# Two transfers per sequence for the row neighbours of a stencil, and the adapter's down projection on the unmixed x

## The chip, the cores and the metric

The kernel runs on one core of one Trainium2 chip. The metric is the device time of one execution in microseconds. Three executions of the kernel before took 927.98, 929.03 and 930.13 us, a median of 929.03.

## The reference

There are 32 sequences of 128 tokens with 512 features. Four stages follow each other, each added to its input:

```python
x = x + L0(x)   # scores = tanh(x W1 + b1) v; masked softmax over tokens (prefix, postfix or cloze); p x / count
x = x + L1(x)   # z = relu(x Wd[prof] + bd); y = x + z Wu[prof] + bu; layer norm of y, gain, bias
x = x + L2(x)   # zX*lap_x(x) + zY*lap_y(x) + zR*x*(1-x); lap_x over features, lap_y over tokens, reflect at the ends
x = x + L3(x)   # h = gelu(x W1 + b1), 2048 wide; [h W2 + b2, h We[expert] + be]
```

The Laplacian over tokens is, for a row p of the 128, `x[p-1] - 2 x[p] + x[p+1]`, where row -1 is row 1 and row 128 is row 126. The weights of L1 and the last 128 columns of L3 are chosen per sequence.

## The kernel before, in words

Tokens lie on the 128 partitions. Two sequences form a pair; 16 pairs are worked through. The last stage (L3, here "the MLP") of pair p runs in the same loop step as the first three stages (the "front") of pair p + 1. A step has 16 slots, one for each 128 of the 2048 hidden features; in slot t, PE runs `mlp_in(p, t)` (12 matmuls of 256 columns), then the pieces of the front that the table STEADY puts in this slot (`front_piece`), then `mlp_out(p, t - 1)` (6 matmuls of 512 columns). All MLP products are made of three products of rounded parts: a value is split into a rounded part (`_hi`, made by ACT or DVE) and a rest (`_lo`, made by DVE). In each slot ACT computes the gelu, and DVE makes `h_hi` (line 687) and `h_lo` (line 689), for which the outward product of the slot waits.

Each engine has its own program, written out in slot order; nothing is reordered. An engine that waits at one of its pieces of the front holds back its part of the MLP behind it. The DMA queue is SP's: every transfer is issued by SP in the order of its program, and a wait there holds back all later transfers. Semaphores tie the engines together; `need(engine, sem, n)` is a wait.

The first pair's front runs alone, before any MLP, by the table OPENING (26 slots; the "opening"), while the MLP's weights are loaded and split. Step 0 splits the rest of the weights. Steps 1 to 14 are alike (the "steady steps"). Step 15 has no front.

The front of one sequence, in order: scores and softmax (`hid`, `score`); `pt`, the probabilities are transposed; `pool`, the mix over tokens in three split products, scaled and added to x by DVE (line 719, `x1`); `turn`, x1 is transposed (lines 831 to 834); `down`, the adapter's down projection of x1 with 4 matmuls in full f32 (line 902; each shows as two records); `up` in three split products; the norm; `x2` (DVE, line 748). Then the stencil: POOL adds the feature neighbours (line 467), DVE makes the nonlinear term (line 756), and `lap` multiplies the split x2 with a constant 128 x 128 matrix that holds the Laplacian over tokens, two matmuls (lines 921 and 923). DVE adds both (lines 761 and 765), which makes `x3`. At the end of the step PE transposes x3 (`turn_x3`).

Of the kernel before, what the change touches and what calls it, by code (L numbers as in the profile page):

```python
# [51 lines left out]
OPENING = dict(pen=0, hid=0, score=1, split_x=(0, 1), pt=(1, 3), pool=(1, 5), turn=(4, 7), down=(6, 7),  # L52
               up=(6, 10), norm=(10, 11), x2=(11, 11), hi2=(11, 13), lo2=(13, 13), lap=(14, 15),
# [29 lines left out]
def build(nc, x, xT, pt, prof, zXYR, expert, l0_w1, cols_src, dw, db, uw, ub, lng, lnb,  # L83
          w1, w2, b2, we, be, out):
    with ExitStack() as ctx:
# [13 lines left out]
        shapes = dict(w1=[P, DC, HID], w2e=[P, HC, W2C], l0_w1=[P, DC, P], xT=[P, DC * TOK])  # L99
        with ExitStack() as loaded:  # L100
            w1_raw, w2e_raw, l0_w1_raw, xT_raw = (loaded.enter_context(nc.sbuf_tensor(f"{n}_raw", shape, F32))
                                                  for n, shape in shapes.items())
        w1_lo, w2e_lo, l0_w1_lo, xT_lo = (sb(f"{n}_lo", shape, F32R) for n, shape in shapes.items())
        w1_hi, w2e_hi, l0_w1_hi = (sb(f"{n}_hi", shapes[n], F32R) for n in ("w1", "w2e", "l0_w1"))
        res = sb("res", [P, 2, D])
# [8 lines left out]
        x1T_v = xT_raw[:, :].rearrange("p (j c n) -> p j c n", j=2, c=DC)  # L114
        xT_lo = xT_lo[:, :].rearrange("p (c n) -> p c n", c=DC)
# [4 lines left out]
        xT_hi = scratch[0][:, :].rearrange("p (c n) -> p c n", c=DC)  # L120
# [30 lines left out]
        lap = sb("lap", [P, P], F32R)  # L151
# [25 lines left out]
        small = psum("small", [P, 4, P])  # L177
# [39 lines left out]
        x1T_done, x1T_made = sem("x1T_done"), sem("x1T_made")  # L217
# [8 lines left out]
        v_made, lap_done, x3_made = sem("v_made"), sem("lap_done"), sem("x3_made")  # L226
# [11 lines left out]
        def _(sp):  # L238
# [3 lines left out]
            def load_xT(s):  # L242
                need(sp, down_done, 2 * s)
                sp.dma_start(xT_v, xT[:, bass.ds(s * TOK, TOK)].rearrange("(c p) n -> p c n", p=P)).then_inc(xT_in, 16)

            def load_x(s):
                for j in range(2):
                    need(sp, wide_lo_made[j], 3 * s)
                need(sp, u_made, 2 * s)
                need(sp, nb_made, 2 * s)  # L250
                sp.dma_start(xt[:, :, :], x[bass.ds(2 * s, 2)].rearrange("j p n -> p j n")).then_inc(x_in, 16)

            def load_down(e, j, k):
                need(sp, z_made, 0 if isinstance(k, int) and k == 1 else k)
                sp.dma_start(adapter(k)[0], dw[bass.ds(e, 1)].rearrange("a (c p) n -> p (a c) n", p=P)).then_inc(dw_in[j], 16)
                sp.dma_start(db_sb[:, j:j + 1], db[bass.ds(e, 1)].rearrange("a (p o) -> p (a o)", o=1)).then_inc(dw_in[j], 16)
# [56 lines left out]
            def step(p, front, mlp):  # L313
# [13 lines left out]
                for t in range(HC if mlp else OPENING_SLOTS):  # L327
# [12 lines left out]
                    if front and mlp and t == at["load_up"][0]:  # L340
                        load_up(e1, 1, 3 * s + 2)
# [6 lines left out]
                    if more and t == at["load_up"][1]:  # L348
                        load_up(e2, 0, 3 * s + 2)
# [24 lines left out]
            es_first = [index(1, j) for j in range(2)]  # L374
            load_biases(e_first, 0, 0)
            load_down(e_first, 0, 0)
# [22 lines left out]
        def _(pool):  # L399
# [6 lines left out]
            lap_raw = ya[:, 0, 0:P]  # L406
            fill(lap_raw, 0.0)
            fill(half[:, :], -0.5)
            pool.wait_ge(masks_made, 5)
# [24 lines left out]
            def step(p, front, mlp):  # L434
# [3 lines left out]
                for t in range(HC if mlp else OPENING_SLOTS):  # L438
# [10 lines left out]
                    for j in range(2 if front else 0):  # L449
# [31 lines left out]
        def _(act):  # L481
# [9 lines left out]
            def step(p, front, mlp):  # L491
# [4 lines left out]
                for t in range(HC if mlp else OPENING_SLOTS):  # L496
# [6 lines left out]
                    if front and t == at["hid"]:  # L503
                        need(act, hid_done, s + 1)
                        need(act, sc_done, s)
                        act.activation(th[:, :], sc[:, 0, :], ACT.Tanh, bias=l0_b1_sb[:, 0:1]).then_inc(th_made, 1)
# [5 lines left out]
                    for j in range(2 if front else 0):  # L512
                        k = 2 * s + j
                        if t == at["split_x"][j]:

                            need(act, x_in, 16 * (s + 1))
                            need(act, lap_done, k - 1)
                            act.copy(wide_hi[j], xt[:, j, :]).then_inc(wide_hi_made[j], 1)  # L518
                        if t == at["pt"][j]:

                            if j == 0:
                                need(act, up_done, k)
# [474 lines left out]
```

## Time and profile before

| what | us |
|---|---|
| median of three executions | 929.03 |
| span of the profiled execution | 928.2 |
| fastest and slowest of the three | 927.98, 930.13 |
| PE busy | 887.6 |
| DVE busy | 692.9 |
| ACT busy | 406.3 |
| POOL busy | 226.6 |

The span runs from the first to the last instruction of the profiled execution. No time of its own is given for that execution; the median of the three is 0.8 us above its span. PE is TensorE, PEld its weight loads, DVE VectorE, ACT ScalarE, POOL GpSimd, SP SyncE with the DMA queue. Matmul records overlap, so the cost of one in a row is the distance between two starts, not its duration. DMA share is the mean busy share of the core's 16 DMA engines in a stretch.

### The profile page before, as it was taken

To read this page: it belongs to the slowest core of one execution; us is meant where nothing else is said; L and a number is where in the kernel's file an instruction comes from. 1 tells how busy PE (TensorE), PEld (TensorE's weight loads), DVE (VectorE), ACT (ScalarE), POOL (GpSimd) and SP (SyncE) were. 2 spreads that over 40 slices of the span, in tenths; PEclk is the share of its full clock that TensorE was granted. 3 is DMA by queue.
4 is the path that set the end of the run, shared out by engine and by line. 5 is a ranking of instruction groups with operands and counts; after the bars stand their busy time and mean duration, and the time that the engine had idled before them with its cause. 6 is when DMAs were issued, how large, how long until landed. Compare 5 with 4: busy or idle time off the path is not lost.

```text
span 928.2 us, 18778 instructions
## 1 busy us (share of the span) xinstructions
PE 887.6 (96%) x5624; PEld 799.2 (86%) x5624; DVE 692.9 (75%) x1514; ACT 406.3 (44%) x824; POOL 226.6 (24%) x226
## 2 busy tenths in 40 slices
PE   5198899999999999999999999999999999999998
PEld 3087799999989999999999999999999999999987
DVE  5879868779586876958687696877769687776833
ACT  3455454434445443444544345354534535353321
POOL 2727222131312213131221303122120312212110
PEclk8679999999999999999999999999999999999999
DMA  7927425244352533524252343426335342623100
GB/s 221 316 69 207 129 81 161 89 114 146 85 158 75 157 96 105 156 85 157 69 164 93 100 156 92 147 73 167 94 93 161 96 140 80 158 96 93 59 19 23
DMA packets 139144, 110.92 MB, mean 120 GB/s; under 512 B 13556, under 2 KB 114548, under 8 KB 139124
## 3 DMA queue, kind: packets, MB, share of 16 engines
q1 hardware_dynamic: 139124, 110.69, 40.8%
q8 instruction: 8, 0.13, 0.1%
q14 instruction: 12, 0.10, 0.0%
HBM read 102.26 MB, written 8.39 MB: 119 GB/s over the span
## 4 chain that ended last, share of the span: by engine, by line
PE 89%; DVE 4%; issue 2%; SPq 2%; DMA 1%; POOL 1%; ACT 1%; DVEq 0%; POOLq 0%
PE h_ps L808 38%; PE acc L825 36%; PE small L902 3%; PE sc L860 2%; PE turn L833 2%; PE wide L842 1%; PE wide L840 1%; PE wide L844 1%; PE wide L923 1%; PE wide L921 1%; PE wide L833 1%; PE sc L875 1%; DMA w2e_raw<-in_we 1%; DVE w_lo L626 1%; DMA w2e_raw<-in_ub 1%
## 5 line engine op out<-in xcount | busy, mean ns | idle before, releaser
L500 ACT ACTIVATE h_ps<-h_ps,cols 128x256 f32<-128x256 f32 x256 | 114.7, 448 | 430.0 <-PE h_ps L808 429.8
L687 DVE CAST h_hi<-h_ps 128x256 fp32r<-128x256 f32 x256 | 108.6, 424 | 183.9 <-ACT h_ps L500 178.6
L825 PE MATMUL acc<-w2e_hi,h_hi 128*128 128x512 f32 x512 | 212.5, 415 | 0.1
L825 PE MATMUL acc<-w2e_lo,h_hi 128*128 128x512 f32 x512 | 201.3, 393 | 0.0
L825 PE MATMUL acc<-w2e_hi,h_lo 128*128 128x512 f32 x512 | 200.7, 392 | 0.0
L808 PEld LDWEIGHTS h_ps<-x3T_hi,w_hi 128*128 128x128 f32 x1024 | 156.7, 190 | 21.1 <-DVE w_lo L626 1.1
L808 PE MATMUL h_ps<-x3T_lo,w_hi 128*128 128x256 f32 x1024 | 165.3, 284 | 0.0
L808 PE MATMUL h_ps<-x3T_hi,w_lo 128*128 128x256 f32 x1024 | 165.1, 284 | 0.0
L808 PE MATMUL h_ps<-x3T_hi,w_hi 128*128 128x256 f32 x1024 | 164.3, 283 | 0.8 <-DVE w_lo L626 0.8
L808 PEld LDWEIGHTS h_ps<-x3T_lo,w_hi 128*128 128x128 f32 x1024 | 141.8, 192 | 0.0
L808 PEld LDWEIGHTS h_ps<-x3T_hi,w_lo 128*128 128x128 f32 x1024 | 141.6, 192 | 0.0
L825 PEld LDWEIGHTS acc<-w2e_hi,h_lo 128*128 128x128 f32 x512 | 96.3, 188 | 22.3
L689 DVE TENSOR_TENSOR h_lo<-h_ps,h_hi 128x256 fp32r<-128x256 f32 x256 | 108.7, 424 | 8.8
L825 PEld LDWEIGHTS acc<-w2e_hi,h_hi 128*128 128x128 f32 x512 | 96.7, 189 | 16.1 <-DVE h_lo L689 0.5
L825 PEld LDWEIGHTS acc<-w2e_lo,h_hi 128*128 128x128 f32 x512 | 96.9, 189 | 14.5
L456 POOL TENSOR_TENSOR ya<-xt,ub_sb 128x512 f32<-128x512 f32 x31 | 49.5, 1596 | 194.9 <-DVE xt L719 194.9
L447 POOL TENSOR_TENSOR res<-x,b_sb 128x384 f32<-128x384 f32 x32 | 38.8, 1211 | 234.4 <-DMA out_x<-res 234.4
L639 DVE TENSOR_TENSOR w2e_lo<-w2e_raw,w2e_hi 128x512 fp32r<-128x512 f32 x120 | 83.1, 692 | 2.1 <-ACT w2e_hi L489 1.9
L489 ACT CAST w2e_hi<-w2e_raw 128x512 fp32r<-128x512 f32 x120 | 73.5, 612 | 0.0
L467 POOL TENSOR_TENSOR ya<-xt 128x510 f32<-128x510 f32 x32 | 33.2, 1036 | 159.9 <-DVE xt L748 159.9
L631 DVE TENSOR_TENSOR scratch<-xt,scratch 128x512 fp32r<-128x512 f32 x64 | 46.9, 732 | 3.6 <-ACT scratch L518 3.6
L461 POOL TENSOR_TENSOR x<-xt,lnb_sb 128x512 f32<-128x512 f32 x31 | 40.8, 1316 | 0.0
(135 smaller groups left out, 1132.0 us busy)
## 6 DMA issues: line engine op xcount, KB each, us to landing
w2e_raw<-in_we SPq DMA_DIRECT2D x256, 128.0 KB, 2.4
xt<-in_x SPq DMA_DIRECT2D x16, 512.0 KB, 3.5
out_x<-res SPq DMA_DIRECT2D x32, 256.0 KB, 2.1
ub_sb<-in_ub SPq DMA_DIRECT2D x31, 256.0 KB, 4.0
lnb_sb<-in_lnb SPq DMA_DIRECT2D x31, 256.0 KB, 5.4
dw_sb<-in_dw SPq DMA_DIRECT2D x31, 256.0 KB, 3.4
uw_sb<-in_uw SPq DMA_DIRECT2D x31, 256.0 KB, 4.9
lng_sb<-in_lng SPq DMA_DIRECT2D x31, 256.0 KB, 3.9
```

Source lines behind the costliest of these rows:

```text
L447: pool.tensor_tensor(res[:, j, 0:SH], x3[:, j, 0:SH], b2_sb[:, :], ALU.add).then_inc(res_made, 1)
L456: pool.tensor_tensor(ya[:, j, :], xt[:, j, :], tables(k)[0], ALU.add).then_inc(xb_made, 1)
L461: pool.tensor_tensor(x3[:, j, :], xt[:, j, :], tables(k)[1], ALU.add).then_inc(xb_made, 1)
L467: pool.tensor_tensor(ya[:, j, 1:D - 1], xt[:, j, 0:D - 2], xt[:, j, 2:D], ALU.add).then_inc(nb_made, 1)
L489: act.copy(experts_of(w2e_hi, c), experts_of(w2e_raw, c)).then_inc(e_hi_made, 1)
L500: act.activation(h_slot(t), h_slot(t), ACT.Gelu, bias=b1_sb[:, t:t + 1]).then_inc(gelu_made, 1)
L631: dve.tensor_tensor(wide_lo[j], source, wide_hi[j].bitcast(F32), ALU.subtract).then_inc(wide_lo_made[j], 1)
L639: dve.tensor_tensor(experts_of(w2e_lo, c), experts_of(w2e_raw, c), experts_of(w2e_hi, c).bitcast(F32), ALU.subtract).then_inc(e_lo_made, 1)
L687: dve.tensor_copy(h_hi[:, t % 2, :], h_slot(t)).then_inc(h_hi_made, 1)
L689: dve.tensor_tensor(h_lo[:, t % 2, :], h_slot(t), h_hi[:, t % 2, :].bitcast(F32), ALU.subtract).then_inc(h_lo_made, 1)
L808: last = pe.matmul(h_slot(t), w[:, c, t * P:(t + 1) * P], v[:, c, :], start=(c == 0 and i == 0), stop=(c == DC - 1 and i == 2))
L825: last = pe.matmul(acc[j][:, :], v[:, t % 2, j * P:(j + 1) * P], w[:, t, cols], start=(t == 0 and i == 0), stop=(t == HC - 1 and i == 2))
```

## The change

**Stencil.** The matrix `lap`, its two matmuls and the split of x2 for them are gone. SP copies x2 inside SBUF: `above[j]` gets each row's upper neighbour, `below[j]` its lower one. Each is one transfer of 127 rows of 2 KB and one of the single reflected row. POOL adds the two into `xt` (a new wait for the transfers and for three earlier steps of DVE and POOL), and DVE's last mix (line 761 in the new file) waits for that. The centre term -2 zY goes into the table `qb`.

**Adapter.** The softmax is scaled on DVE and the identity added to it (stage `soft`), so that `pool` gives x1 at once. The down projection is applied to x first: U = x Wd, 4 matmuls (stage `u`), and one matmul (stage `z`) multiplies U with the transposed probabilities. The transposes of x1 (`turn`) are gone. ACT copies x1 out of PSUM in place of DVE. `xT_lo` now lies in the scratch buffers, which `above` and `below` also use.

**Order.** All pieces of the front move to earlier slots; x2 of the two sequences is made in slots 7 and 10, before in 9 and 11. The transfers for `down` move ahead.

```diff
@@ schedule (slot of each stage, for the first and second sequence of a pair) @@
-STEADY = dict(pen=0, hid=0, score=1, split_x=(3, 5), pt=(3, 5), pool=(4, 6), turn=(5, 7), down=(6, 8),
-              up=(7, 9), norm=(8, 10), x2=(9, 11), hi2=(10, 12), lo2=(11, 13), lap=(12, 14), split_xT=15,
-              load_bias=(5, 9), load_down=(6, 8), load_up=(6, 9), load_gain=(8, 11), load_xT=9, load_x=13)
+STEADY = dict(pen=0, hid=0, score=1, split_x=(1, 3), soft=2, u=(2, 5), pt=(3, 6), pool=(4, 7), z=(4, 7), up=(5, 8),
+              norm=(6, 9), x2=(7, 10), hi2=(8, 11), lo2=(9, 12), mix=(10, 13), split_xT=15,
+              load_bias=(5, 9), load_down=(3, 7), load_up=(5, 8), load_gain=(7, 10), load_xT=9, load_x=14)
+        above, below = ([a[:, i * D:(i + 1) * D].bitcast(F32) for a in scratch] for i in range(2))
+        xT_hi, xT_lo = (a[:, :].rearrange("p (c n) -> p c n", c=DC) for a in scratch)
@@ SP @@
+            def shift_rows(s, j):
+
+                need(sp, x2_made, 2 * s + j + 1)
+                for dst, to, src in ((above[j], slice(1, P), slice(0, P - 1)), (above[j], slice(0, 1), slice(1, 2)),
+                                     (below[j], slice(0, P - 1), slice(1, P)), (below[j], slice(P - 1, P), slice(P - 2, P - 1))):
+                    sp.dma_start(dst[to, :], xt[src, j, :]).then_inc(shifted[j], 16)
             def load_x(s):
-                for j in range(2):
-                    need(sp, wide_lo_made[j], 3 * s)
-                need(sp, u_made, 2 * s)
-                need(sp, nb_made, 2 * s)
+                need(sp, x3_made, 2 * s)
+                    for j in range(2 if front else 0):
+                        if t == at["x2"][j]:
+                            shift_rows(s, j)
@@ POOL @@
+                        if t == at["lo2"][j]:
+                            need(pool, shifted[j], 64 * (s + 1))
+                            need(pool, u_made, k + 1)
+                            need(pool, nb_made, k + 1)
+                            need(pool, edge_made, k + 1)
+                            pool.tensor_tensor(xt[:, j, :], above[j], below[j], ALU.add).then_inc(rows_made, 1)
@@ ACT @@
+                        if t == at["u"][j]:
+
+                            need(act, u_done, k + 1)
+                            need(act, sc_done, s + 1)
+                            act.copy(th[:, j * P:(j + 1) * P], turn[:, 0, :]).then_inc(u_copied, 1)
-                        if t == at["turn"][j]:
-                            need(act, x1T_done, k + 1)
-                            act.copy(x1T_v[:, j, :, :], turn[:, :, :]).then_inc(x1T_made, 1)
+                            need(act, wide_lo_made[j], 2 * s + 1)
+                            act.copy(xt[:, j, :], wide_of(j, mlp)).then_inc(x1_made, 1)
-                            act.copy(wide_hi[j], xt[:, j, :]).then_inc(wide_hi_made[j], 1)
                     if mlp and more and t == at["split_xT"]:
 
-                        need(act, lap_done, 2 * s + 1)
+                        need(act, rows_made, 2 * s + 2)
@@ DVE @@
+                    if front and t == at["soft"]:
...
+                        for j in range(2):
+                            dve.scalar_tensor_tensor(prob[:, j, :], prob[:, j, :], rden[:, j:j + 1], ident[:, :],
+                                                     ALU.mult, ALU.add).then_inc(soft_made, 1)
-                            dve.scalar_tensor_tensor(xt[:, j, :], wide_of(j, mlp), rden[:, j:j + 1], xt[:, j, :],
-                                                     ALU.mult, ALU.add).then_inc(x1_made, 1)
-                            split_wide_lo(xt[:, j, :], j, 3 * s + 2)
-                            need(dve, lap_done, k + 1)
-                            dve.scalar_tensor_tensor(x3[:, j, :], wide_of(j, mlp), zy[:, bass.ds(k, 1)], x3[:, j, :],
+                            need(dve, rows_made, k + 1)
+                            dve.scalar_tensor_tensor(x3[:, j, :], xt[:, j, :], zy[:, bass.ds(k, 1)], x3[:, j, :],
@@ PE @@
+                    if t == at["u"][j]:
...
+                        for c in range(DC):
+                            last = pe.matmul(turn[:, 0, :], xT_v[:, c, j * P:(j + 1) * P], adapter(k)[0][:, c, :],
+                                             start=(c == 0), stop=(c == DC - 1))
-                        transposes(turn, xt[:, j, :], x1T_done)
-                        for c in range(DC):
-                            last = pe.matmul(small[:, 1, :], adapter(k)[0][:, c, :], x1T_v[:, j, c, :], start=(c == 0),
-                                             stop=(c == DC - 1))
+                    if t == at["z"][j]:
+                        need(pe, at_made, k + 1)
+                        need(pe, u_copied, k + 1)
+                        need(pe, side_lo_made, 4 * s + 2 * j)
+                        pe.matmul(sc[:, 0, 0:P], th[:, j * P:(j + 1) * P], prob[:, j, :], start=True, stop=True).then_inc(down_done, 1)
-                        pe.matmul(wide_of(j, mlp), lap[:, :], wide_hi[j], start=True, stop=False)
-                        need(pe, wide_lo_made[j], 3 * s + 3)
-                        pe.matmul(wide_of(j, mlp), lap[:, :], wide_lo[j], start=False, stop=True).then_inc(lap_done, 1)
```

On SP's queue, in the steady step around slots 7 and 8, before. The names are those of the tiles; `in_` is device memory:

```order
L298 DMA w2e_raw<-in_we 128x2x128
L277 DMA lng_sb<-in_lng 128x512 [waits scaled_made]
L255 ISA [waits z_made]
L255 DMA dw_sb<-in_dw 128x4x128
L256 ISA
L256 DMA db_sb<-in_db 128x1
L304 REGISTER_ALU
L298 ISA [waits out_done]
L298 DMA w2e_raw<-in_we 128x2x128
```

The same place with the change:

```order
L283 DMA lng_sb<-in_lng 128x512 [waits scaled_made]
L260 ISA [waits u_done]
L260 DMA dw_sb<-in_dw 128x4x128
L262 ISA [waits z_made]
L262 DMA db_sb<-in_db 128x1
L252 DMA scratch<-xt 127x512 [waits x2_made]
L252 DMA scratch<-xt 1x16x32
L252 DMA scratch<-xt 127x512
L252 DMA scratch<-xt 1x16x32
L265 DMA uw_sb<-in_uw 128x512 [waits wide_lo_made1]
L310 REGISTER_ALU
L304 ISA [waits out_done]
```

Four transfers that wait for x2 of the first sequence (`x2_made`) now stand ahead of the up weights and of the next expert weights. The same four stand again after the bias and gain loads of slots 9 and 10, for the second sequence. A transfer of one row is issued as 16 pieces of 32 elements, one of 127 rows is issued whole.

On DVE, in the steady step where x2 of the second sequence is made and the first sequence is mixed, before:

```order
L631 TENSOR_TENSOR scratch<-xt,scratch 128x512 [waits wide_hi_made0]
L756 TENSOR_TENSOR x<-x,xt 128x512 [waits q_made]
L80 REGISTER_ALU [waits scaled_made]
L748 TENSOR_TENSOR xt<-ya,x 128x512 [waits x1T_done,xb_made]
L751 TENSOR_SCALAR ya<-xt 128x2 [waits x2_made]
L684 REGISTER_ALU
L687 CAST h_hi<-h_ps 128x256 [waits out_done,gelu_made]
L689 TENSOR_TENSOR h_lo<-h_ps,h_hi 128x256 [waits h_hi_made]
L761 REGISTER_ALU [waits nb_made,edge_made,u_made]
L761 SCALAR_TENSOR_TENSOR x<-ya,zxyr,x 128x512
L765 REGISTER_ALU [waits lap_done,v_made]
L765 SCALAR_TENSOR_TENSOR x<-wide,zxyr,x 128x512
```

The same place with the change:

```order
L687 CAST h_hi<-h_ps 128x256 [waits out_done,gelu_made]
L689 TENSOR_TENSOR h_lo<-h_ps,h_hi 128x256 [waits h_hi_made]
L757 REGISTER_ALU [waits nb_made,edge_made,u_made]
L757 SCALAR_TENSOR_TENSOR x<-ya,zxyr,x 128x512
L761 REGISTER_ALU [waits rows_made,v_made]
L761 SCALAR_TENSOR_TENSOR x<-xt,zxyr,x 128x512
L80 REGISTER_ALU [waits scaled_made]
L745 TENSOR_TENSOR xt<-ya,x 128x512 [waits xb_made]
L748 TENSOR_SCALAR ya<-xt 128x2 [waits x2_made]
L638 REGISTER_ALU
L639 TENSOR_TENSOR w2e_lo<-w2e_raw,w2e_hi 128x2x2x128 [waits e_hi_made]
L684 REGISTER_ALU
```

The split of x2 (line 631) is gone. The last mix of the first sequence now waits for `rows_made`, POOL's sum of the shifted rows, and x2 of the second sequence, which before stood ahead of the mixes of the first, now stands behind them.

## Rows read from the trace of the kernel before

**Rows 1.** Page: busy time and share of the span of each engine.
```profile
PE 887.6 (96%) x5624; PEld 799.2 (86%) x5624; DVE 692.9 (75%) x1514; ACT 406.3 (44%) x824; POOL 226.6 (24%) x226
```
**Rows 2.** Page: chain that ended last, shares of the span by engine.
```profile
PE 89%; DVE 4%; issue 2%; SPq 2%; DMA 1%; POOL 1%; ACT 1%; DVEq 0%; POOLq 0%
```
**Rows 3.** Windows: PE, PEld, DVE, ACT, POOL busy (count), PEclk, DMA share, GB/s.
```profile
400.00:800.00 400.00, 400.00 (x2590) 363.58 (x2589) 303.22 (x681) 179.72 (x369) 91.05 (x89) 1.00 0.40 117
```
**Rows 4.** Timeline of PE (start, us, line): where steps 0, 1, 15 begin.
```profile
49.92 1.19 PE L808 MATMUL h_ps<-x3T_hi,w_hi 128*128 128x256 f32 x4 [0.77 <-DVE w_lo L626]
51.76 1.10 PE L808 MATMUL h_ps<-x3T_lo,w_hi 128*128 128x256 f32 x4
...
117.06 0.63 PE L808 MATMUL h_ps<-x3T_hi,w_hi 128*128 128x256 f32 x4
...
878.93 0.65 PE L808 MATMUL h_ps<-x3T_hi,w_hi 128*128 128x256 f32 x4
```
**Rows 5.** Timeline of PE in one steady step: adapter, turn and stencil products.
```profile
409.35 1.06 PE L902 MATMUL small<-xT_raw,dw_sb 128*128 128x128 f32 x8
410.17 0.47 PE L840 MATMUL wide<-scratch,side_hi 128*128 128x512 f32 x1
...
414.45 0.60 PE L833 MATMUL turn<-ident,xt 128*128 128x128 f32 x4
414.81 0.48 PE L825 MATMUL acc<-w2e_hi,h_hi 128*128 128x512 f32 x1
...
430.56 0.40 PE L921 MATMUL wide<-scratch,lap 128*128 128x512 f32 x1
431.03 0.40 PE L825 MATMUL acc<-w2e_hi,h_hi 128*128 128x512 f32 x1
```
**Rows 6.** Timeline of a steady step, slots 2 and 3: ACT and PE.
```profile
398.05 0.45 ACT L500 ACTIVATE h_ps<-h_ps,cols 128x256 f32<-128x256 f32 x1
399.54 0.27 PE L883 MATMUL small<-ident,prob 128*128 128x128 f32 x1
```
**Rows 7.** Page: issue of the stores, KB each, us to landing.
```profile
out_x<-res SPq DMA_DIRECT2D x32, 256.0 KB, 2.1
```
**Rows 8.** Windows as in rows 3: load of x; stretch of loads.
```profile
438.20:439.40 1.20, 1.20 (x10) 1.12 (x10) 1.07 (x3) 0.00 (x0) 0.00 (x0) 1.00 1.00 381
80.00:93.00 13.00, 10.86 (x66) 9.34 (x67) 12.40 (x21) 6.58 (x13) 8.85 (x6) 1.00 0.98 283
```
**Rows 9.** DMA view, 436.5 to 441 us, same load, 40 slices.
```profile
GB/s 0 0 0 0 0 0 0 0 0 0 0 0 91 127 127 455 273 400 309 364 455 346 455 364 455 255 164 18 0 27 177 319 309 255 78 146 255 309 241 119
```
**Rows 10.** Timeline of SP: the two stores of a steady step.
```profile
390.41 1.02 SPq L311 DMA_DIRECT2D out_x<-res  x2
```
**Rows 11.** Timeline of DVE: x2 in the opening, step 0, steady step.
```profile
29.53 0.69 DVE L748 TENSOR_TENSOR xt<-ya,x 128x512 f32<-128x512 f32 x1
...
92.47 0.68 DVE L748 TENSOR_TENSOR xt<-ya,x 128x512 f32<-128x512 f32 x1
...
422.91 0.68 DVE L748 TENSOR_TENSOR xt<-ya,x 128x512 f32<-128x512 f32 x1
```
**Rows 12.** Page: POOL's neighbour sum and DVE's mix (x31), mean ns.
```profile
L467 POOL TENSOR_TENSOR ya<-xt 128x510 f32<-128x510 f32 x32 | 33.2, 1036 | 159.9 <-DVE xt L748 159.9
...
L765 DVE SCALAR_TENSOR_TENSOR x<-wide,zxyr,x 128x512 f32<-128x512 f32 x31 | 23.3, 751 | 3.5
```
**Rows 13.** Timeline of the opening: splits on POOL beside a product on DVE.
```profile
35.42 9.78 POOL L431 TENSOR_TENSOR w2e_lo<-w2e_raw,w2e_hi 128x640 fp32r<-128x640 f32 x5
...
41.79 2.02 DVE L756 TENSOR_TENSOR x<-x,xt 128x512 f32<-128x512 f32 x1
```
**Rows 14.** Chain of waits: one outward piece of a slot on PE.
```profile
115.83 1.39 PE acc L825 x6
```
**Rows 15.** Windows as in rows 3: the clock after the opening.
```profile
49.90:57.00 7.10, 7.08 (x28) 6.38 (x29) 3.97 (x11) 2.34 (x4) 0.00 (x0) 0.57 0.38 121
57.00:60.00 3.00, 3.00 (x20) 2.69 (x19) 2.30 (x5) 2.55 (x5) 1.56 (x1) 1.00 0.00 0
```

More of the change, by code:

```diff
@@ L176, in build @@
         sc = psum("sc", [P, 2, TOK])
-        small = psum("small", [P, 4, P])
+        small = psum("small", [P, P])
         turn = psum("turn", [P, DC, P])
@@ L700, in step @@
                             setup_counts()
+                    if front and t == at["soft"]:
+                        need(dve, exp_made, 2 * s + 2)
+                        dve.tensor_tensor(den[:, :], esum[:, :], cnt[:, bass.ds(2 * s, 2)], ALU.mult).then_inc(den_made, 1)
+                        need(dve, den_made, s + 1)
+                        need(dve, soft_made, 2 * s)
+                        dve.reciprocal(rden[:, :], den[:, :]).then_inc(rden_made, 1)
+                        need(dve, rden_made, s + 1)
+                        for j in range(2):
+                            dve.scalar_tensor_tensor(prob[:, j, :], prob[:, j, :], rden[:, j:j + 1], ident[:, :],
+                                                     ALU.mult, ALU.add).then_inc(soft_made, 1)
+                        if not mlp:
+                            setup_stencil()
                     for j in range(2 if front else 0):
@@ L877, in front_piece @@
                     k = 2 * s + j
+                    if t == at["u"][j]:
+                        need(pe, dw_in[j], 32 * (s + 1))
+                        need(pe, xT_in, 16 * s)
+                        need(pe, u_copied, k)
+                        need(pe, x3T_lo_made, 2 * s)
+                        for c in range(DC):
+                            last = pe.matmul(turn[:, 0, :], xT_v[:, c, j * P:(j + 1) * P], adapter(k)[0][:, c, :],
+                                             start=(c == 0), stop=(c == DC - 1))
+                        last.then_inc(u_done, 1)
                     if t == at["pt"][j]:
@@ L880, in front_piece @@
                             pe.wait_ge(masks_made, MASK_OPS)
-                        need(pe, exp_made, k + 1)
-                        need(pe, side_lo_made, 4 * s + j)
-                        pe.transpose(small[:, 0, :], prob[:, j, :], ident[:, :]).then_inc(pT_done, 1)
+                        need(pe, soft_made, k + 1)
+                        need(pe, side_lo_made, 4 * s + 2 * j - 1)
+                        need(pe, at_made, k)
+                        pe.transpose(small[:, :], prob[:, j, :], ident[:, :]).then_inc(pT_done, 1)
                     if t == at["pool"][j]:
@@ L897, in front_piece @@
-                    if t == at["down"][j]:
-                        need(pe, x1T_made, k + 1)
-                        need(pe, dw_in[j], 32 * (s + 1))
-                        need(pe, side_lo_made, 4 * s + j + 2)
-                        for c in range(DC):
-                            last = pe.matmul(small[:, 1, :], adapter(k)[0][:, c, :], x1T_v[:, j, c, :], start=(c == 0),
-                                             stop=(c == DC - 1))
-                        last.then_inc(down_done, 1)
@@ L905, in front_piece @@
[L905 to L923 removed]
+                            need(pe, y_made, k)
@@ L950, in _ @@
             mlp_out(NPAIR - 1, HC - 1)
-TAB_OPS = 19
-MASK_OPS = 14
+TAB_OPS = 20
+MASK_OPS = 7
 def experts_of(w2e, c):
```

129 lines of the change are left out of this document (39 added, 90 removed).

## Prediction

> **What bounds the kernel now.** I read the page first. PE is busy 96% of the span, DVE 75%, ACT and POOL far less [rows 1], and the chain that ended last runs through PE for 89% [rows 2]. The windows say the same of the steady steps: from 400 to 800 us PE is busy all the time at the full clock, the 16 DMA engines 40% [rows 3]. So in a steady step only PE's own work counts, as long as nobody is late. Steps 1 and 15 begin at 117.06 and 878.93 us, which makes 54.42 us a step; before them lie an opening of 49.9 us and a step 0 of 67 us, and 49.3 us lie behind [rows 4].
>
> **PE's work.** Removed per sequence: four transposes, 0.36 us from start to next start, and two stencil products, 0.47 us. The down projection keeps its eight records (0.82 us, 0.10 each); z adds two, 0.2 us [rows 5]. For a pair that is 1.66 - 0.41 = 1.25 us less.
>
> **Softmax and adapter.** One wait appears. In slot 1 ACT now splits x (0.6 us, as long as its other copies) ahead of the gelu of slot 2, which ended at 398.50 [rows 6]. It would end at 399.1, DVE's two halves of h at 400.0, the scaled softmax (two small operations and a 128-column product, 0.75 us) at 400.75. PE would ask for it at 399.54 plus the 0.82 us of U, at 400.36 [rows 5, 6]. That is 0.4 us a step, and the outward product of slot 2 is queued behind it. DVE loses two splits and two additions of 512 columns and gains two of 128; its remaining order leaves PE a few tenths in slots 7 to 11. The cover for all of this is the slot PE runs ahead; with it gone each late microsecond of DVE is one of PE.
>
> **The shifting transfers.** Each sequence waits for two transfers of 127 rows of 2 KB, 260,096 bytes, and two of one row. Nothing in the trace shows such a transfer: all there have 128 rows (or a few words). Bounds from both sides: a store of 256 KB in 128 rows lands in 2.1 us with all engines sharing it [rows 7]. At the other end a single engine does it all. In a load of x the 16 engines move 381 GB/s at a share of 1.00, 23.8 GB/s each [rows 8], so one engine needs 260,096 / 23.8 = **10.9 us** for one such transfer. In single slices of that load 455 GB/s were reached [rows 9], 28.4 each: 9.1 us. In a stretch full of loads, small packets among them, it is 283 at 0.98, 18.0 each: 14.4 us [rows 8].
>
> I take one engine. The order of instructions shows why: a transfer of one row is cut into 16 equal pieces of 32 elements before it is issued, one of 127 rows is left whole. The outer count is thus what is dealt to the engines. 128 rows deal as 8 each; 127 is prime and has no equal parts. The Trainium skill, page "DMA: Bandwidth & Descriptors", section "Why a DMA increments its semaphore by 16 and not by 1", states it outright: the number of engines is the largest up to 16 that divides the outer sizes of both sides, and for 127 partitions it is 1. No transfer of this trace can show it. By that rule the sum is the one below; without it, it is that of the first rival. The same page's Specifications give about 27 GiB/s per engine, by which I estimate 9.0 us a transfer and some 122 us less in all; no row here shows one engine alone.
>
> Both large transfers of a sequence go through the same queue, so they follow each other: with t = 10.9 a sequence's **trip** from x2 to its neighbour rows is 0.5 us issue [rows 10], 1.4 us fixed (2.1 less the 0.7 that 256 KB take at 381 GB/s) [rows 7, 8], 2t, and POOL's sum, 1.0 [rows 12]: 2.9 + 2t = 24.7 us. The slots leave three between x2 and the mix, 8.5 us. So this is on the path, twice per step: DVE waits at the first sequence's mix, and x2 of the second stands behind that wait, so its trip can't start earlier.
>
> A steady step then is:
> - x2 of the first sequence: it ended at 423.6, 34.4 us into its step (389.2 = 117.06 + 5 x 54.42) [rows 4, 11]; two slots earlier (2 x 2.8, a slot being an outward piece of 1.39 [rows 14] and an inward one as long): 28.8.
> - first trip 2.9 + 2t, mix and x2 of the second 0.75 + 0.7 [rows 11, 12], second trip 2.9 + 2t, mix 0.75.
> - the second trip starts behind 1.8 MB of loads issued meanwhile, 0.11 MB on this engine, 4.8 us, of which half is done by then: 2.3.
> - the tail: DVE's h of slot 14 (0.85), then an outward piece, the last transposes, an outward piece, 1.39 + 0.36 + 1.39 = 3.1 [rows 5, 14]. PE has stood for 20 us by then. After its idle time in the opening it ran at a granted clock of 0.57 until 57 us, that is mostly at the 1.2 GHz level, and at 1.00 after [rows 15]; so these 3.1 us count double: 7.1 with h.
>
> Sum 46.2 + 4t = 89.8 us, against 54.42.
>
> The opening: x2 of both is made back to back from 30.2 us on [rows 11], so four transfers follow each other: 30.2 + 1.9 + 4t = 75.7; sum and mix 1.8; then DVE's four weight splits, which ran before at 0.7 us but now fall beside POOL's splits of w2, where a DVE operation took 2.02 us [rows 13], 8 us; 0.7 for the rest of x3. That is 86.2 where the third product began at 51.76 [rows 4], so 84.4 for the start of step 0. Step 0: x2 ended at 93.2, 43.2 us into it [rows 4, 11], less two slots 37.6; then as above 17.4 + 4t, and 5 us for the loads that keep the engines full until 93 us [rows 8]: 103.6. In all 84.4 + 103.6 + 14 x 89.8 + 49.3 = 1494 us of span, 64t of it in the transfers; with the 0.8 us by which the median of the runs lies above the profiled span, **1495 us**. PE's 1.25 us are lost in it.
>
> **Rivals.**
> - *The rows are dealt to all engines* (eight to most, seven to one). For it: every transfer seen runs on all of them. Against it: nothing shows unequal parts, and the one-row transfers are cut into equal ones. A trip is then 1.9 + 2 x 0.7 + 1.0 = 4.3 us against 8.5, hidden. A step gains 1.25 - 0.4 = 0.85 us, 14 of them 12; the opening loses two splits of about 2.0 us beside POOL [rows 13], 4. 928.2 - 16 + 0.8 = **913 us**, faster. It turns on one point: whether a trip is below 8.5 us, that is t below 2.8.
> - *As that, but the gain is eaten* by more waits than the one I found (the up weights now have 5 us to land, DVE has 0.4 us left in slot 11): 0.85 us a step gone, **929 us**, no change.
> - *One engine per transfer, but each large transfer its own.* Then above and below run side by side: 32t in place of 64t, **1147 us**. Against it: they stand in one queue and nothing chooses.
>
> **How the numbers follow.** One engine for all: 0.86. Own engine each: 0.04. Dealt to all: 0.10, of which 0.09 faster and 0.01 the same. The predicted time is the first case's. Its bounds come from 798 + 64t: 1380 at 9.1 us, 1720 at 14.4. The upper row has many small packets, these are all 2 KB, so I weigh it little; 1395 to 1630 (t from 9.3 to 13.0, or 10.9 with 7 us wrong elsewhere in each step) holds that case some 9 times in 10, which makes about 8 in 10 in all. The other cases lie outside. A measurement of this kernel tells 0.2% from no change. Faster 0.09, same 0.01, slower 0.90.
>
> **What would show it.** If it is right, the landing of the row transfers takes over 20 us; POOL's sum in line 469 is released by a DMA; DVE idles at line 761 some 20 us twice a step; PE is busy about 60% with two gaps per step, and the granted clock drops behind them; the mean DMA share falls though the transfers got slower. Steps are near 90 us. If POOL's sum waits for DVE's product instead and the landing is near 3 us, the first rival holds. A landing near 13 us would be the third. The sum would be off where one engine alone is faster than its sixteenth of 381 GB/s, or where the second trip doesn't queue behind the first mix.

## The result, and the profile after

The changed kernel takes **1464.12 us** (median; 1462.96 to 1467.69, 4 runs) against 929.05 us of the kernel before (927.98 to 930.13, 4 runs): a ratio of 1.5765, 95% interval 1.5742 to 1.5789. The forecast was 1495 us, 1395 to 1630. The profiled execution spans 1463.0 us, so its sums stand 1.1 us under the median.

The page after: busy time by engine and the chain, as in rows 1 and 2, then two of the costliest groups (as in rows 12, with idle time and who ended it), and the issues of the row transfers (KB each; a time to landing would follow):

```profile
PE 943.7 (65%) x5496; PEld 836.6 (57%) x5496; DVE 695.0 (48%) x1483; ACT 400.8 (27%) x856; POOL 275.0 (19%) x251
...
PE 30%; issue 26%; DMA 21%; DVE 9%; SPq 9%; POOL 3%; ACT 1%; DVEq 0%; POOLq 0%; ACTq 0%
DMA scratch<-xt 20%; PE acc L821 13%; PE h_ps L804 11%; SPq L252 7%; POOL xt L469 3%; DVE h_hi L687 2%; PE turn L879 2%; DVE xt L745 1%; PE sc L855 1%; DVE h_lo L689 1%; DVE w2e_lo L639 1%; PE wide L829 1%; DVE x L752 1%; ACT h_ps L502 1%; 
...
L761 DVE SCALAR_TENSOR_TENSOR x<-xt,zxyr,x 128x512 f32<-128x512 f32 x32 | 26.4, 825 | 498.6 <-POOL xt L469 498.6
...
L469 POOL TENSOR_TENSOR xt<-scratch 128x512 f32<-128x512 f32 x32 | 40.4, 1261 | 646.3 <-DMA scratch<-xt 646.3
...
scratch<-xt SPq DMA_DIRECT2D x64, 254.0 KB
```

PE did a little more work in busy time (943.7 for 887.6 us, part of it at the lower clock) and stands 35% of a span that was filled to 96% [rows 1]. PE's share of the chain fell from 89% [rows 2] to 30%; the row transfers hold 20% as DMA and 7% as SP's issue. POOL waits for a landing 646.3 us, DVE for POOL's sum 498.6, or 15.6 us each time. The page gives the transfers no time to landing at all.

The longest of the waits (engine, line, what it waited for; us in total, times, longest):

```profile
POOL xt L469 <- DMA scratch<-xt: 646.3, 32, 23.4
```

32 waits of up to 23.4 us are one for each sequence. The chain of waits through one steady step (start, us, what) shows how they follow each other. It names the transfers in the first trip (a "trip" here is the time from the end of x2 to the landing of its neighbour rows); in the second it calls POOL's wait "issue", but the wait is among the 32 for the transfers:

```profile
396.50 0.69 DVE xt L745
397.21 0.72 SPq L252
...
403.00 18.04 DMA scratch<-xt
...
421.10 1.27 POOL xt L469
...
423.23 0.69 DVE xt L745
...
427.80 19.75 issue
447.59 1.27 POOL xt L469
...
450.64 2.93 PE acc L821 x6
453.57 0.84 PE wide L829 x4
454.41 1.39 PE acc L821 x6
455.80 1.42 PE h_ps L804 x12
```

x2 of the first sequence ends at 397.19, its neighbour rows are there at 421.10; x2 of the second ends at 423.92, just behind the first mix, and its rows are there at 447.59. Two trips of 23.9 and 23.7 us stand in series, with 2.8 us between them, for POOL's sum, the mix and x2.

How fast is the transfer itself? The windows (columns as in rows 3) of two stretches with hardly anything else in flight, and of the two gaps of PE:

```profile
400.00:411.00 11.00, 10.90 (x71) 9.76 (x69) 6.71 (x15) 2.54 (x6) 2.21 (x2) 1.00 0.06 24
427.00:437.00 10.00, 10.00 (x57) 9.01 (x56) 2.87 (x6) 0.90 (x2) 0.00 (x0) 0.83 0.07 25
410.00:420.00 10.00, 0.90 (x8) 0.69 (x6) 0.00 (x0) 0.00 (x0) 0.00 (x0) 0.66 0.50 142
440.00:450.00 10.00, 0.00 (x0) 0.00 (x0) 0.95 (x2) 1.91 (x4) 1.26 (x1) 0.53 0.22 68
```

In the first two the share of the 16 DMA engines is 0.06 and 0.07, about one in sixteen, at 24 and 25 GB/s. (In the third and fourth, loads run beside the transfers.) In slices of the DMA view that hold nothing but the transfers the rate is mostly 23 or 26 GB/s:

```profile
GB/s 13 16 13 13 16 26 23 29 26 26 26 23 26 26 26 26 23 26 26 26 23 26 29 52 195 52 195 35 212 37 209 28 26 26 24 21 21 9 0 0
```

At 25.5 GB/s, my reading of these slices, a transfer of 260,096 bytes is t = 10.2 us. The step itself, by the timeline of PE (start, us, instruction; in brackets idle time and who ended it): step 0 begins at 90.91, step 1 at 194.84 and step 15 at 1413.81; the two gaps of one steady step stand between.

```profile
90.91 1.20 PE L804 MATMUL h_ps<-x3T_hi,w_hi 128*128 128x256 f32 x4 [0.77 <-DVE w_lo L626]
96.67 1.22 PE L804 MATMUL h_ps<-x3T_lo,w_hi 128*128 128x256 f32 x4 [3.71 <-DVE x3T_lo L776]
...
194.84 0.65 PE L804 MATMUL h_ps<-x3T_hi,w_hi 128*128 128x256 f32 x4
...
426.43 0.80 PE L821 MATMUL acc<-w2e_hi,h_hi 128*128 128x512 f32 x1 [15.53 <-DVE h_lo L689]
...
450.64 0.80 PE L821 MATMUL acc<-w2e_hi,h_hi 128*128 128x512 f32 x1 [13.29 <-DVE h_lo L689]
...
1413.81 0.63 PE L804 MATMUL h_ps<-x3T_hi,w_hi 128*128 128x256 f32 x4
```

(1413.81 - 194.84) / 14 = **87.07 us** a step, where it was 54.42 [rows 4]. The steps of the change alternate between some 86.5 and 87.6 us; the one shown, from 369.16 to 455.64, is one of the shorter.

### The profile page after: what moved, and what is told of

The parts are those of the page before. It is cut to its first block, busy times and chain, and to the rows that moved or that the text cites. A ratio compares the mean times of both kernels' runs of the same rounds, so it can differ in the third digit from the quotient of the medians.

```text
span 1463.0 us, 18584 instructions
## 1 busy us (share of the span) xinstructions
PE 943.7 (65%) x5496; PEld 836.6 (57%) x5496; DVE 695.0 (48%) x1483; ACT 400.8 (27%) x856; POOL 275.0 (19%) x251
## 4 chain that ended last, share of the span: by engine, by line
PE 30%; issue 26%; DMA 21%; DVE 9%; SPq 9%; POOL 3%; ACT 1%; DVEq 0%; POOLq 0%; ACTq 0%
DMA scratch<-xt 20%; PE acc L821 13%; PE h_ps L804 11%; SPq L252 7%; POOL xt L469 3%; DVE h_hi L687 2%; PE turn L879 2%; DVE xt L745 1%; PE sc L855 1%; DVE h_lo L689 1%; DVE w2e_lo L639 1%; PE wide L829 1%; DVE x L752 1%; ACT h_ps L502 1%; DVE w_lo L626 1%
## 5 line engine op out<-in xcount | busy, mean ns | idle before, releaser
L821 PE MATMUL acc<-w2e_hi,h_hi 128*128 128x512 f32 x512 | 238.8, 466 | 433.1 <-DVE h_lo L689 433.0
L821 PEld LDWEIGHTS acc<-w2e_hi,h_hi 128*128 128x128 f32 x512 | 107.6, 210 | 455.5 <-DVE h_lo L689 407.8
L761 DVE SCALAR_TENSOR_TENSOR x<-xt,zxyr,x 128x512 f32<-128x512 f32 x32 | 26.4, 825 | 498.6 <-POOL xt L469 498.6
L821 PE MATMUL acc<-w2e_lo,h_hi 128*128 128x512 f32 x512 | 218.9, 428 | 0.0
L821 PE MATMUL acc<-w2e_hi,h_lo 128*128 128x512 f32 x512 | 217.2, 424 | 0.0
L804 PEld LDWEIGHTS h_ps<-x3T_hi,w_hi 128*128 128x128 f32 x1024 | 164.3, 199 | 23.3 <-issue 1.1
L469 POOL TENSOR_TENSOR xt<-scratch 128x512 f32<-128x512 f32 x32 | 40.4, 1261 | 646.3 <-DMA scratch<-xt 646.3
L491 ACT CAST w2e_hi<-w2e_raw 128x512 fp32r<-128x512 f32 x120 | 74.2, 619 | 196.2 <-DMA w2e_raw<-in_we 196.2
L821 PEld LDWEIGHTS acc<-w2e_hi,h_lo 128*128 128x128 f32 x512 | 107.2, 209 | 26.7
L821 PEld LDWEIGHTS acc<-w2e_lo,h_hi 128*128 128x128 f32 x512 | 108.8, 213 | 14.1
L639 DVE TENSOR_TENSOR w2e_lo<-w2e_raw,w2e_hi 128x512 fp32r<-128x512 f32 x120 | 108.0, 900 | 12.6 <-ACT w2e_hi L491 12.6
L552 ACT ACTIVATE x<-xt,qb,nzr 128x512 f32<-128x512 f32 x32 | 25.9, 810 | 244.9 <-DVE xt L745 244.9
```

The lines of the kernel that those rows point to most:

```text
L469: pool.tensor_tensor(xt[:, j, :], above[j], below[j], ALU.add).then_inc(rows_made, 1)
L491: act.copy(experts_of(w2e_hi, c), experts_of(w2e_raw, c)).then_inc(e_hi_made, 1)
L639: dve.tensor_tensor(experts_of(w2e_lo, c), experts_of(w2e_raw, c), experts_of(w2e_hi, c).bitcast(F32), ALU.subtract).then_inc(e_lo_made, 1)
L804: last = pe.matmul(h_slot(t), w[:, c, t * P:(t + 1) * P], v[:, c, :], start=(c == 0 and i == 0), stop=(c == DC - 1 and i == 2))
L821: last = pe.matmul(acc[j][:, :], v[:, t % 2, j * P:(j + 1) * P], w[:, t, cols], start=(t == 0 and i == 0), stop=(t == HC - 1 and i == 2))
```

## The experiments

All measured against the kernel before in the same series (929.2 to 930.1 us). Two theories stood at the start: that the row transfers run on one engine and in series, and that something else in the change (the adapter's new order, POOL's sums) takes the time.

**Where the rows are cut.** First the same bytes in pieces of 112 and 15 rows. This adds two completions to each sequence, so the count that POOL waits for goes from 64 to 96:

```
-    sp.dma_start(dst[to, :], xt[src, j, :]).then_inc(shifted[j], 16)
+    n = to.stop - to.start
+    for a, b in (((0, 112), (112, n)) if n > 1 else ((0, 1),)):
+        sp.dma_start(dst[to.start + a:to.start + b, :],
+                     xt[src.start + a:src.start + b, j, :]).then_inc(shifted[j], 16)
...
-    need(pool, shifted[j], 64 * (s + 1))
+    need(pool, shifted[j], 96 * (s + 1))
```

> Each transfer of 127 rows is cut into one of 112 and one of 15 rows; nothing else changes, the same bytes move. Theory (a transfer is dealt in equal parts over its row count, so 127 rows all go through one DMA engine, at one packet of 2 KB in 0.08 us): 112 rows deal as 7 to each of 16 engines, 0.6 us, 15 rows as one each; a trip from x2 to POOL's sum falls from 24 us to about 4.5 us, inside the 8.5 us of the slots, DVE no longer idles at line 761, and the time is that of the first rival of the prediction, 905 to 920 us. Rival (copies inside SBUF, or the wait for them on SP's queue, are slow whatever their row count): more transfers make it slower still, 1460 us or more.

Measured: 952.64 us, ratio 1.0253 (1.0235 to 1.0270). 511 of the 535 us that the change costs went with the new cut of the rows. Its transfers land in 2.5 us:

```profile
scratch<-xt SPq DMA_DIRECT2D x64, 224.0 KB, 2.5
```

But it isn't the 905 to 920 expected: some 40 us were unexplained.

**The same with 128 rows, not shifted** (the kernel leaves out the shift and the reflected rows, two transfers for each sequence in all):

> Above and below are each filled by one transfer of all 128 rows, unshifted; the shift by one row and the two reflected rows are left out, the bytes are the same but for 2 KB. Theory (row count): 8 rows for each of 16 engines, a trip of about 4 us, 905 to 920 us. Rival (copies inside SBUF are slow): still near 1460 us, with trips near 24 us.

Measured: 952.5 us in one run. Four transfers a step or twelve, the time is the same, so the 40 us don't hang on how many transfers there are.

**A cut at 122**, pieces of 122 and 5 rows:

> 127 rows are cut into 122 and 5. Theory that the number of engines is the largest one up to 16 that divides the row count: 122 = 2 x 61 goes over 2 engines, 61 packets each, 4.9 us for each of the two large transfers, a trip of 3.4 + 2 x 4.9 = 13.2 us, and by 64 times the 5.3 us saved per transfer 1463 - 339 = about 1125 us. Rival 1 (any count but 127 is spread over all engines, only the odd prime is special): 905 to 920 us. Rival 2 (copies in SBUF are slow): 1460 us.

Measured: 1127.23 us in one run. (1464.1 - 1127.2) / 64 = 5.3 us taken off each large transfer. Two engines with 61 rows each would need 4.9 us for the 10.2 of one, which takes off 5.3. The windows agree: in a microsecond with nothing but its row transfers in flight it moves 58 GB/s, where the change moved 24. (Its DMA share there, 0.18, is above two of sixteen; that stays unexplained.)

```profile
399.00:400.00 1.00, 1.00 (x5) 0.83 (x4) 0.00 (x0) 0.00 (x0) 0.00 (x0) 0.50 0.18 58
```

**One large transfer** for each sequence (the rows below are left out; POOL adds those above to themselves):

> Only the upper neighbours are transferred, 127 rows and one; POOL adds that tile to itself, the lower neighbours are left out. Theory (both large transfers share one engine, one after the other, on the path twice a step): 32 times 10.2 us less, 1463 - 326 = about 1137 us, a trip of 13.7 us. Rival (each large transfer has an engine of its own and they ran side by side): no change, 1463 us.

Measured: 1114.15 us in one run, 23 below the 1137 expected. (1464.1 - 1114.2) / 32 = 10.9 us for each transfer that is gone: t, 0.2 of POOL's sum (1.04 us with one tile as both inputs, 1.26 with two) and about the 0.5 of an issue [rows 10]. The two had stood one behind the other; side by side, nothing would have been saved.

**Blocks in the columns**: 127 rows, each as 4 blocks of 128 values.

```
-    sp.dma_start(dst[to, :], xt[src, j, :]).then_inc(shifted[j], 16)
+    sp.dma_start(dst[to, :].rearrange("p (c n) -> p c n", c=4),
+                 xt[src, j, :].rearrange("p (c n) -> p c n", c=4)).then_inc(shifted[j], 16)
```

> The change with its transfers of 127 rows as they are, but each row's 512 values written as 4 blocks of 128 (an outer size of 4 beside the 127). If any outer size counts that divides by 16 or less, 4 engines share a transfer of 508 pieces of 512 bytes, each 127 pieces, and the time is 955 to 1010 us. If only the number of rows counts, one engine has all 508: by 65 KB pieces' own rate about 1464 us, and up to 2700 us if a piece of 512 bytes takes the .08 us of one of 2 KB.

Measured: 1466.56 us in one run, its longest wait of POOL for a landing 23.3 us as before. Of the shape of this transfer only the number of rows counts. The Trainium skill, page "DMA: Bandwidth & Descriptors", section "Why a DMA increments its semaphore by 16 and not by 1", says that the slowest dimension longer than one decides, and that as many engines are used as the largest divisor up to 16. That gives 1 for 127 and 2 for 122; the rates of 24 and 58 GB/s agree, and so does this run for 127 x 4.

**The adapter's part alone.** The change with the old stencil in it: lap and its two products on PE, the split copies of x2 that they need, no row transfers.

```
-    need(pool, shifted[j], 64 * (s + 1))
-    pool.tensor_tensor(xt[:, j, :], above[j], below[j], ALU.add).then_inc(rows_made, 1)
...
+    need(pe, wide_hi_made[j], 3 * s + 3)
+    pe.matmul(wide_of(j, mlp), lap[:, :], wide_hi[j], start=True, stop=False)
+    need(pe, wide_lo_made[j], 3 * s + 3)
+    pe.matmul(wide_of(j, mlp), lap[:, :], wide_lo[j], start=False, stop=True).then_inc(lap_done, 1)
```

> The adapter's part alone: the down projection on x ahead of the mixing, the softmax kept at slot 2 and split_x at (1, 3), but the row stencil again as products with lap on TensorE, with the split copies that they need; no row transfer. Theory: in the steady step this part takes .54 us of TensorE's work away (by spacing of starts in the run with rows cut at 112: 1.47 us less in all, of which .93 are the two stencil products) and gives .5 us back in the wait for the softmax, so a step stays at 54.4 us; the opening is longer by 8 to 10 us, since the product for U of the second sequence is now wanted at about 14 us and its weights land at 22.6. Expected 937 us, 933 to 941. Rival: the opening's wait is hidden behind the weight splits on VectorE, and the time is 922 to 930.

Measured: 953.31 us, ratio 1.0245 (1.0228 to 1.0262), outside both ranges. The opening's 10 us are there; the wait is the one named (timeline of PE):

```profile
22.66 2.08 PE L881 MATMUL turn<-res,xT_raw 128*128 128x128 f32 x8 [8.40 <-DMA db_sb<-in_db]
...
59.97 1.19 PE L806 MATMUL h_ps<-x3T_hi,w_hi 128*128 128x256 f32 x4 [0.77 <-DVE w_lo L627]
...
448.53 0.50 PE L823 MATMUL acc<-w2e_hi,h_hi 128*128 128x512 f32 x1 [0.34 <-DVE h_lo L690]
```

The first inward product is at 59.97 for 49.92 [rows 4]. What I hadn't expected is the step, 55.20 us instead of 54.42. The last row is a stall like one that the run cut at 112 has too, and there it is longer. Its timeline of DVE and POOL, and PE behind them:

```profile
440.78 1.67 DVE L742 TENSOR_TENSOR ya<-ya,lng_sb 128x512 f32<-128x512 f32 x1
...
444.03 0.75 DVE L763 SCALAR_TENSOR_TENSOR x<-xt,zxyr,x 128x512 f32<-128x512 f32 x1
444.70 0.68 DVE L747 TENSOR_TENSOR xt<-ya,x 128x512 f32<-128x512 f32 x1
...
445.52 1.53 DVE L641 TENSOR_TENSOR w2e_lo<-w2e_raw,w2e_hi 128x512 fp32r<-128x512 f32 x1
447.42 0.42 DVE L691 TENSOR_TENSOR h_lo<-h_ps,h_hi 128x256 fp32r<-128x256 f32 x1
...
440.42 1.47 POOL L471 TENSOR_TENSOR xt<-scratch 128x512 f32<-128x512 f32 x1 [1.37 <-DVE x L754]
445.46 1.04 POOL L465 TENSOR_TENSOR ya<-xt 128x510 f32<-128x510 f32 x1 [3.57 <-DVE xt L747]
...
416.69 0.30 PE L890 MATMUL small<-ident,prob 128*128 128x128 f32 x1 [0.21 <-DVE prob L711]
...
447.89 0.50 PE L823 MATMUL acc<-w2e_hi,h_hi 128*128 128x512 f32 x1 [1.16 <-DVE h_lo L691]
```

Slot 10 holds the mix of the first sequence (two operations, the second at 444.03) and x2 of the second (444.70); then DVE's split of w2e takes 1.53 us where it takes 0.69 elsewhere, as it starts when POOL's L465 has begun, and L742 took 1.67 beside POOL's L471. The halves of h wait behind all that and PE waits 1.16 us for them, 1.3 by the spacing of its starts. The adapter's part alone has no L471: its L741, the same product as L742 here, takes 0.69 us, its split still 1.53 beside the old neighbour sum, and PE waits only 0.34 us. The Trainium skill, page "SBUF — State Buffer", section "SBUF: two separate sides", states that a VectorE operation with two inputs in SBUF and a GpSimd operation that reads SBUF exclude each other, and that the later one waits; the end of L641 at 447.05, 0.55 us behind the end of POOL's 1.04 at 446.50, agrees roughly; 0.69 us counted from there would end at 447.19. The other stall, at 416.69, is the softmax's.

**One entry of the order**, split_x (2, 3) for (1, 3), the mix where it was:

> The change with its row transfers cut at 112 rows and split_x (2, 3) alone, the mix still at (10, 13). Theory: only the wait before the transpose of the softmax goes (.5 us in each of 14 steps by the spacing of starts): 952.6 - 7 = 945.6 us, 944 to 948, and the other entry is worth the rest, some 22 us. Rival: the two stalls are one (what is saved at the first is waited for at the second): 951 to 953 us.

Measured: 945.79 us, ratio 1.0179 (1.0163 to 1.0194). The softmax's wait costs 0.5 us a step, 55.12 to 54.60; slot 10 still costs the rest, and the rival, that the two stalls are one, is out.

**Both entries:**

```
-    split_x=(1, 3), ... mix=(10, 13)
+    split_x=(2, 3), ... mix=(11, 13)
```

> The change with its row transfers cut at 112 rows, and two entries of the order moved: split_x (2, 3) in place of (1, 3) and mix (11, 13) in place of (10, 13). Theory: two stalls of a steady step go, .5 us before the transpose of the softmax and 1.3 us before an outward product that waits for h_lo behind x2, the mix and a split on VectorE in the same slot: 952.6 - 14 x 1.8 = 927.4 us, 925 to 932. Rival: VectorE is behind because its instructions are stretched while GpSimd works (.69 to 1.5 us), and the stall only moves to another slot: 940 to 953 us.

Measured: **923.81 us**, ratio 0.9929 (0.9912 to 0.9946), 0.7% faster than the kernel before. No stall is left: in the windows PE is busy all of a stretch of which it had missed 16 us in the run with the transfers cut alone. This run, then that one:

```profile
150.00:800.00 650.00, 650.00 (x4203) 591.31 (x4202) 523.67 (x1114) 295.80 (x637) 193.05 (x173) 1.00 0.50 141
```

```profile
150.00:800.00 650.00, 633.81 (x4059) 572.33 (x4058) 507.29 (x1074) 286.06 (x610) 184.63 (x167) 1.00 0.47 137
```

The stretched operations on DVE are still there; they now fall where nothing waits. So the stretches alone don't hold PE up; no run keeps the mix in slot 10 and takes both of them away.

**And the second sequence's down weights first**, in the opening:

```
-    load_weights(0, es_first)
     load_down(e_second, 1, 1)
+    load_weights(0, es_first)
```

> As the run with the two entries moved, and in the opening the second sequence's down weights are loaded ahead of the first group of MLP weights. Theory: TensorE's wait of 8.3 us at 22.6 us ends some 7 us sooner and the start of the first MLP slot with it: 5 to 8 us less than that run. Rival: the opening is bound by the loads of the MLP weights and VectorE's splits of them, and the time is the same within 1.5 us.

Measured: **921.70 us**, ratio 0.9905 (0.9888 to 0.9921), 2.1 us less, between the two expectations. PE's wait for those weights shrank from 8.47 us to 5.37, and so did the start of step 0, by 2.6 us (timeline of PE; the first inward product of the run before stood at 56.94):

```profile
20.20 2.08 PE L881 MATMUL turn<-res,xT_raw 128*128 128x128 f32 x8 [5.37 <-DMA db_sb<-in_db]
...
54.36 1.19 PE L806 MATMUL h_ps<-x3T_hi,w_hi 128*128 128x256 f32 x4 [0.77 <-DVE w_lo L628]
```

**Issues on two queues** in the opening: ScalarE issues the second sequence's six transfers, in place of SyncE's twelve in a row.

```
+    if not mlp and j == 1 and t == at["x2"][j]:
+        shift_rows(act, s, j)
```

> As the run with the order's two entries moved and the second sequence's down weights first, and in the opening the six row transfers of the second sequence are issued by ScalarE, beside SyncE's six for the first. Theory: the 8.5 us that SyncE takes to issue twelve hold the second sum of neighbours back by some 1.4 to 3 us, which is all that this can give: 1.5 us less than 921.7 us, 918.7 to 921. Rival: ScalarE's issues (some 4 us) delay its splits of the MLP weights, for which VectorE and TensorE wait: same or up to 3 us longer, 921.5 to 925.

Measured: 923.47 us, ratio 0.9939 (0.9925 to 0.9952); the rival was right. ACT's issues and what DVE waited for (timelines):

```profile
40.22 4.95 ACTq L245 DMA_DIRECT2D scratch<-xt  x6
45.21 0.62 ACT L488 CAST w_hi<-w_raw 128x512 fp32r<-128x512 f32 x1 [7.02 <-issue]
...
45.86 0.69 DVE L630 TENSOR_TENSOR w_lo<-w_raw,w_hi 128x512 fp32r<-128x512 f32 x1 [5.47 <-ACT w_hi L488]
```

ACT was 4.95 us with the issues, its split of w1 came behind them, and DVE waited 5.47 us for it.

Steps and openings side by side, by the third and the last of the sixteen second-layer score products in each trace (start, us; 13 steps lie between the two):

| kernel | median us | first | last | a step |
|---|---|---|---|---|
| before | 929.05 | 121.37 | 828.83 | 54.42 |
| the change | 1464.12 | 199.17 | 1330.70 | 87.04 |
| adapter alone | 953.31 | 134.31 | 851.88 | 55.20 |
| cut at 112 | 952.64 | 133.77 | 850.32 | 55.12 |
| and split_x | 945.79 | 134.72 | 844.45 | 54.60 |
| and mix | 923.81 | 132.33 | 823.62 | 53.18 |
| and down weights | 921.70 | 131.06 | 822.41 | 53.18 |
| and two queues | 923.47 | 132.75 | 824.38 | 53.20 |

## Why the prediction was right, and where it wasn't

**The mechanism held.** One engine for 127 rows, both large transfers of a sequence in series, and two trips in series in a step: the first two were tested alone (cut at 122, one large transfer), the third is read from the chain of waits. Of the signs, DVE's idle time at line 761 was to be some 20 us and is 15.6, and the granted clock in and behind the gaps did fall. The deciding point of the first rival, t below 2.8 us, was missed by far: t is 10.2.

**The terms of the steady step**, forecast at 89.8 us, measured 87.07; in the step whose chain is shown above:
- Up to x2 of the first sequence: 28.8 forecast, 397.19 - 369.16 = 28.0.
- A trip with POOL's sum: 24.7 forecast, 25.2 and 24.9 measured. It is nearly right by luck, as errors cancel: 2t is 20.4 for 21.8, what is fixed is 3.5 and 3.3 for 1.9, and POOL's sum 1.26 for 1.0. I had priced the sum by one that reads one tile twice [rows 12]; this one reads two, and with one tile as both inputs it took 1.04 us (one large transfer).
- **The backlog of loads, 2.3 us, didn't exist.** The second trip is no longer than the first. The term supposed that loads are issued all through the first trip. But SP, which issues them, is itself held by the transfers until 412.1 (below); what it issues then is through by about 424: the windows of single microseconds give 116 GB/s from 423 to 424 and 25, the row transfers' own rate, from 424 to 425.
- The tail, 7.1 forecast, is 449.80 to 455.64, 5.8. I had doubled all 3.1 us of PE's work. In the chain the outward piece at 450.64 takes 2.93 us and the transposes 0.84, but the outward piece at 454.41 its old 1.39 [rows 14]: without that doubling the term is 5.7. The windows (columns as in rows 3) show the clock: after PE had stood for 13.3 us it was granted at 0.50, the 1.2 GHz level, and from 454.41 on at 1.00, 2.4 GHz.

```profile
450.64:453.50 2.86, 2.86 (x7) 2.17 (x8) 2.83 (x5) 0.00 (x0) 0.00 (x0) 0.50 0.84 264
454.41:455.80 1.39, 1.39 (x8) 1.13 (x8) 0.69 (x1) 0.59 (x1) 0.00 (x0) 1.00 0.00 0
```

14 steps, each on average 89.8 - 87.07 = 2.7 us too long, make 38 us too much.

**The opening was short: its x2 was taken from the old trace.** The step reads "x2 of both is made back to back from 30.2 us on". U now wants the second sequence's down weights ahead of the mixing, and in the opening they land at 22 us, so PE waited 8.2 us and x2 of the two ended at 41.15 and 44.00 (timelines of PE and DVE):

```profile
22.27 2.08 PE L879 MATMUL turn<-res,xT_raw 128*128 128x128 f32 x8 [8.17 <-DMA db_sb<-in_db]
...
40.47 0.68 DVE L745 TENSOR_TENSOR xt<-ya,x 128x512 f32<-128x512 f32 x1
...
43.31 0.69 DVE L745 TENSOR_TENSOR xt<-ya,x 128x512 f32<-128x512 f32 x1
```

Step 0 begins at 90.91 for 84.4. Its own 103.9 us stand beside 103.6, but that is luck too. The working named 86.2 us for the third product of step 0, which began at 96.67, 10.5 late, about as late as x2 (41.15 for 30.2). It had carried over the old 1.8 us between the first product and the third; here they are 5.8, as PE waits 3.71 us at the third for x3. From there to step 1 it is 98.2 us for 101.8. The end, 1463.0 - 1413.8 = 49.2, stands beside 49.3. So 6.5 us more up to step 0 and 38 us less in the steps turn the 1494 us of span into 1463: the 2% between forecast and time is what larger errors leave of each other.

**The rival's size was wrong.** "Dealt to all engines" was to take 913 us; with the rows cut at 112 it takes 952.6, so by its own condition it would have been slower, not faster. Three of its terms failed. The opening was to give 4 us back and took 12.4 with step 0, first of all by the down weights (the adapter's part alone has 10 of them). The step was to be 53.57 us and was 55.12: the saving on PE of 1.25 us was right, as 54.42 - 53.18 = 1.24 shows once both stalls are gone, and the softmax's wait was 0.5 for 0.4; but slot 10 held 1.3 us more (1.4 by the steps of the last two runs, 54.60 and 53.18), of which the prediction said only that DVE "leaves PE a few tenths in slots 7 to 11". It counted DVE's load and not the two operations that grow beside POOL. One grows beside the new sum. The other, the split of w2e, had 0.68 us in the kernel before and stands now right behind x2, where POOL's old neighbour sum begins. The second rival named this as a case and priced it to come out even; the waits cost 1.9 us a step, more than the 1.24 gained.

**The adapter alone** has a step 0.78 us longer. 0.5 for the softmax and 0.5 to 0.6 in slot 10 less what PE saves make that. The saving is 1.24 less the 0.94 of the two stencil products, 0.30 us; the expectation of that run had 0.54.

**Not settled:** that slot 10's stall goes was shown for the mix moved with split_x; the move of the mix alone was not run.

## What to carry to other kernels

Before a transfer between partitions goes on the path, look at its number of rows: 127 ran on one engine in 10.2 us, 112 + 15 landed in 2.5. When an operation is put ahead of others, ask of each of its inputs when it lands in the opening too. And where the bounding engine has no gap, a saving on it exists only if the engines that feed it keep up slot by slot: here 1.24 us saved a step came out as 0.7 lost, until two entries of the order were moved.

## What the hardware showed that I had not expected

**The issuing engine is held by a transfer on one engine.** Timeline of SP in the change, in its opening and in a steady step, and then in the run with both entries moved:

```profile
41.17 35.15 SPq L252 DMA_DIRECT2D scratch<-xt  x8
...
397.21 14.88 SPq L252 DMA_DIRECT2D scratch<-xt  x4
412.20 0.51 SPq L265 DMA_DIRECT2D uw_sb<-in_uw  x1
...
423.94 14.63 SPq L252 DMA_DIRECT2D scratch<-xt  x4
```

```profile
421.49 4.25 SPq L254 DMA_DIRECT2D scratch<-xt  x6
```

Four issues of the change take SP 14.6 to 14.9 us, eight in the opening 35.15, where six of the cut ones take 4.25. Every load behind them in SP's order waits: ACT waited 196.2 us in 15 places for the experts' weights; the chain that ended last has no wait for them. In the chain of waits the issues of a large transfer in the opening take 0.6 to 0.8 us, and those of a single row behind it 3.85, 9.69 and 9.33. The numbers fit a hold until all large transfers but the last have drained: 10.2 + 4.7 us for two of them, 3 x 10.2 + 4.6 for the four of the opening. No run shows what holds SP.

**Some DVE operations grow by up to 1.0 us when they begin beside one on POOL**, 0.69 to 1.53 and 1.67 us in the rows of the run cut at 112; both read two tiles in SBUF. In the kernel before, DVE's L727, with one input in PSUM, began 0.06 us behind POOL's L467 (423.67) and took its 0.69 us. I knew it from the opening, where POOL splits weights without a pause [rows 13]; that a single sum of 1.0 to 1.5 us does it in a steady step, and that this reaches PE, I had not expected. In the kernel before, POOL had one sum of the stencil in a sequence; the change gives it a second.
